# Routing next to its logits, partly summed chunk states, a halved spread of 1/den, and another order of the head

### What is the reference?

```python
def attention(x):                       # x: (4, 512, 128), after a layernorm
    q, k, v = split_heads(x @ qkv_w.T + qkv_b)
    q, k = relu(q) + 1e-6, relu(k) + 1e-6
    kv = cumsum(einsum('bhld,bhle->bhlde', k, v), axis=2)
    num = einsum('bhld,bhlde->bhle', q, kv)
    den = maximum(einsum('bhld,bhld->bhl', q, cumsum(k, axis=2)), 1e-6)
    return merge_heads(num / den) @ out_w.T + out_b

def ffn(x):                             # after a second layernorm
    vals, idx = top_k(softmax(x @ router_w.T), 2)
    return sum over experts e of weight(e) * (gelu(x @ w1[e].T) @ w2[e].T)

x = x + attention(layernorm(x))
x = x + ffn(layernorm(x))
```

### What does the change do?

Five things are moved or rewritten.

- Routing: steps 0 to 12 of batch b-2 come first in iteration b on VectorE, and steps 13 to 17 right behind the division, ahead of the residual. The rank matmuls follow `numerator(b - 1, 3)`. On GpSimd the first four scatters come ahead of the scale of the second layernorm.
- Chunk states: TensorE gives the sums up to each even chunk boundary, and each odd chunk by itself; VectorE adds these with two more operations and applies the head mask in two.
- 1/den: four matmuls of 64 rows each write into two banks, in place of four of 128 rows.
- Shared banks: q, ranks, counts, 1/den and logits use bank 6; transposes, k, the denominator and the states bank 7.
- Head: the weights of q, k and v have a semaphore of their own, x of batch 1 is loaded right after them, q is projected before k, and the statistics of batch 1 come before the q of batch 0.

```diff
 # loads (SyncE)
-            for dst, src in ((w_qkv, qkv_wT), (b_qkv, qkv_bT), (bv, v_b), (w_out, out_wT), (b_out, out_b), (w_rt, router_wT)):
+            for dst, src in ((w_qkv, qkv_wT), (b_qkv, qkv_bT)):
+                sp.dma_start(dst[:], src).then_inc(s_wq, 16)
+            sp.dma_start(x_tok[:, TB:2 * TB, :], x_v[1]).then_inc(s_x[1], 16)
+            for dst, src in ((b_v, v_b), (w_out, out_wT), (b_out, out_b), (w_rt, router_wT)):
                 sp.dma_start(dst[:], src).then_inc(s_wa, 16)
...
 # GpSimd
             front_scale(0)
+            front_scale(1)
             residual_bias(0)
-            front_scale(1)
             for b in range(B):
                 product(b)
                 if b + 1 < B:
                     residual_bias(b + 1)
-                if b >= 1:
-                    back_scale(b - 1)
                 if b >= 2:
                     for i in range(TB * TOPK // 2):
                         sort(b - 2, i)
+                if b >= 1:
+                    back_scale(b - 1)
...
+            sort(B - 2, 0)
+            sort(B - 2, 1)
             back_scale(B - 1)
-            for i in range(TB * TOPK):
+            for i in range(2, TB * TOPK):
                 sort(B - 2, i)
...
 # ScalarE, in iteration b
+                if b >= 2:
+                    back_exp(b - 2)
                 score_out(b, 1)
                 if b + 1 < B:
                     front_k(b + 1)
-                if b >= 2:
-                    back_exp(b - 2)
...
-                if b >= 1:
-                    back_x2T(b - 1)
                 if b + 1 < B:
                     keys_by_token(b + 1)
                 if b >= 1:
+                    back_x2T(b - 1)
                     back_logits(b - 1)
...
 # TensorE
             def front_v(b):
                 if b > 0:
-                    pe.wait_ge(s_den, b)
+                    pe.wait_ge(s_rdr, b)
...
             def chunk_states(b):
-                    for first, last, n in ((2 * t, 2 * t + 1, C), (2 * t + 1, CHUNKS - 1, P)):
+                    for first, last, n in ((TB - 1 + t, TB + t, C), (t, TB - 1, P)):
...
             def replicate_rden(b):
                 pe.wait_ge(s_rden, b + 1)
-                pe.wait_ge(s_set_dve, 5)
-                if b >= 2:
-                    pe.wait_ge(s_rt, ROUTE * (b - 2) + 14)
-                if b == B - 1:
-                    pe.wait_ge(s_tab, 1)
+                pe.wait_ge(s_set_dve, SET_SPREAD)
+                if b + 1 < B:
+                    pe.wait_ge(s_q, b + 2)
                 else:
-                    pe.wait_ge(s_q, b + 2)
-                for t in range(TB):
-                    mm = pe.matmul(ps[:, Y_B, P * t:P * t + P], spread_den[:, t].rearrange("p h e -> p (h e)"),
-                                   rden[:], start=True, stop=True)
+                    pe.wait_ge(s_x2, b)
+                for i in range(2):
+                    for r in range(2):
+                        mm = pe.matmul(ps[:, X_B + r, P * i:P * i + P],
+                                       spread_den[C * r:C * r + C, 2 * r + i].rearrange("p h e -> p (h e)"),
+                                       rden[C * r:C * r + C, :], start=True, stop=True)
...
             front_transpose(0)
+            front_q(0)
             front_k(0)
-            front_q(0)
...
                     numerator(b - 1, TB - 1)
+                if b == B - 1:
+                    count_rows(0)
+                if b >= 2:
+                    back_rank(b - 2)
                 if b + 1 < B:
                     front_transpose(b + 1)
...
                 numerator(b, 1)
-                if b == B - 1:
-                    count_rows(0)
-                if b >= 2:
-                    back_rank(b - 2)
+                replicate_rden(b)
+                score(b, 3)
                 if b + 1 < B:
                     front_v(b + 1)
-                replicate_rden(b)
-                score(b, 3)
+                    keys_by_token(b + 1)
+                numerator(b, 2)
                 if b >= 1:
                     back_transpose(b - 1)
                 if b + 1 < B:
-                    keys_by_token(b + 1)
-                numerator(b, 2)
+                    chunk_states(b + 1)
                 if b >= 1:
                     back_logits(b - 1)
-                if b + 1 < B:
-                    chunk_states(b + 1)
             numerator(B - 1, TB - 1)
-            back_out(B - 1)
             rows_in(0, 0, 0)
             rows_in(1, 1, 0)
-            up(0, 0)
+            back_out(B - 1)
             count_rows(1)
             back_rank(B - 2)
+            up(0, 0)
...
 # VectorE
             def states_out(b):
                 dve.wait_ge(s_stp, b + 1)
+                raw = ps[:, Y_B, 0:(CHUNKS - 1) * GW].rearrange("p (c w) -> p c w", w=GW)
+                dve.tensor_copy(odd[:], raw[:, TB:]).then_inc(s_odd, 1)
+                dve.wait_ge(s_odd, 2 * b + 1)
+                dve.tensor_tensor(odd[:], raw[:, 0:TB - 1], odd[:], ALU.add).then_inc(s_odd, 1)
...
-                                  .to_broadcast([P, CHUNKS - 1, G, GW]), heads, ALU.mult).then_inc(s_state, 1)
+                for src, first, last in ((raw[:, 0:TB], 0, TB), (odd[:], TB, CHUNKS - 1)):
...
+                    dve.tensor_tensor(by_group[:, first:last], src.unsqueeze(2).to_broadcast([P, n, G, GW]),
+                                      heads.unsqueeze(1).to_broadcast([P, n, G, GW]), ALU.mult).then_inc(s_state, 1)
...
+            front_norm(0)
+            dve.wait_ge(s_wq, 16 * QKV_WEIGHTS)
+            dve.tensor_scalar(bq_eps[:], b_qkv[:, 0:1], FEATURE_EPS, None, ALU.add).then_inc(s_set_dve, 1)
+            front_statistics(1)
             dve.wait_ge(s_wa, 16 * WEIGHTS)
...
             for b in range(B):
+                if b >= 2:
+                    route(b - 2, 0, 13)
                 states_out(b)
...
                 if b >= 1:
                     back_divide(b - 1)
                 if b >= 2:
-                    route(b - 2, 0, 13)
+                    route(b - 2, 13, ROUTE)
+                if b == B - 1:
+                    table(0, 0, 1)
                 if b >= 1:
                     back_x2(b - 1)
                     back_statistics(b - 1)
...
                 if b + 1 < B:
                     expand_q(b + 1)
-                if b >= 2:
-                    route(b - 2, 13, ROUTE)
                 if b == B - 1:
-                    table(0, 0, len(TABLE_STEPS[0]))
+                    table(0, 1, len(TABLE_STEPS[0]))
...
+            route(B - 2, 0, 13)
             back_divide(B - 1)
-            route(B - 2, 0, 13)
+            route(B - 2, 13, 15)
+            table(1, 0, 1)
             back_x2(B - 1)
             back_statistics(B - 1)
-            route(B - 2, 13, ROUTE)
+            route(B - 2, 15, ROUTE)
```

More of the change, by code:

```diff
@@ L113, in block_kernel @@
         b_qkv = sb("b_qkv", [P, 3])
-        bv = sb("bv", [P, TB * D])
+        b_v = sb("b_v", [P, D])
+        bv = sb("bv", [P, TB, D])
         bq_eps = sb("bq_eps", [P, 1])
@@ L140, in block_kernel @@
         v_exp = sb("v_exp", [P, 2, M * VW])
+        odd = sb("odd", [P, TB - 1, GW])
         states = sb("states", [P, 2, CHUNKS - 1, D])
@@ L232, in block_kernel @@
         ROUTE, RANKS_AT = 18, 256
-        WEIGHTS = 6
+        QKV_WEIGHTS, WEIGHTS = 2, 4
         KEYS_B, QUERIES_B, VALUES_B, K_TOK_B = 0, 1, NUM_B, NUM_B + 1
+        SET_V, SET_MASK, SET_BQ, SET_BV, SET_SPREAD, SET_ROWS, SET_ALL = 1, 3, 4, 5, 6, 7, 9
         LISTS = ["count", "up", "shift", "tiles_up", "tiles", "end", "at", "ahead", "begun", "behind", "clip", "start",
@@ L250, in counts @@
         def counts():
-            return ps[:, Y_B, 0:E]
+            return ps[:, X_B, 0:E]
         def v_diag(b):
@@ L258, in v_diag, with slot @@
                 "p m (r c) -> p m r c", c=GW)[:, :, :, 0:HD]
+        def slot(c):
+            return c // 2 - 1 if c % 2 == 0 else TB - 1 + c // 2
         def v_block(b, half, m, t, g):
@@ L284, in _ @@
             sp.dma_start(cst[:], const).then_inc(s_cst, 16)
-            for dst, src in ((w_qkv, qkv_wT), (b_qkv, qkv_bT), (bv, v_b), (w_out, out_wT), (b_out, out_b), (w_rt, router_wT)):
+            for dst, src in ((w_qkv, qkv_wT), (b_qkv, qkv_bT)):
+                sp.dma_start(dst[:], src).then_inc(s_wq, 16)
+            sp.dma_start(x_tok[:, TB:2 * TB, :], x_v[1]).then_inc(s_x[1], 16)
+            for dst, src in ((b_v, v_b), (w_out, out_wT), (b_out, out_b), (w_rt, router_wT)):
                 sp.dma_start(dst[:], src).then_inc(s_wa, 16)
-            for b in range(1, B):
+            for b in range(2, B):
                 sp.dma_start(x_tok[:, TB * b:TB * b + TB, :], x_v[b]).then_inc(s_x[b], 16)
@@ L459, in front_xT @@
                     act.wait_ge(s_vp, b)
-                act.copy(xnT[:], ps[:, X_B]).then_inc(s_xT, 1)
+                act.copy(xnT[:], ps[:, Y_B]).then_inc(s_xT, 1)
             def front_k(b):
                 if b == 0:
-                    act.wait_ge(s_wa, 16 * WEIGHTS)
```

(96 more changed lines are left out.)

36 lines of the change are left out of this document (13 added, 23 removed).

### Where does the old version spend its time?

The page is one execution under the profiler, slowest core; times in us unless marked ns, Lnnn a source line. Parts: engine busy times, 40 slices in busy tenths (PEclk is TensorE's granted clock), DMA queues, the critical chain, the costliest instruction groups (busy, mean ns, idle before and its releaser), DMA issues.

```text
span 210.4 us, 7736 instructions
## 1 busy us (share of the span) xinstructions
PE 170.3 (81%) x2779; PEld 135.2 (64%) x2780; DVE 112.6 (54%) x390; ACT 79.0 (38%) x154; POOL 98.5 (47%) x122
## 2 busy tenths in 40 slices
PE   7595699999999999396094859699999999999700
PEld 3252257657675765265093759598899999999600
DVE  6529038349279428876428472488454434444632
ACT  2031645547656621360042230734244434434200
POOL 5504500720703575377307761377776555445620
PEclk9969579999999979969559996999999999999975
DMA  6897000000000011011121220144333222226743
GB/s 195 236 415 324 0 3 5 3 3 3 8 3 3 17 54 44 0 43 54 38 51 54 63 67 27 50 113 131 88 92 94 75 72 57 66 61 185 201 133 117
DMA packets 18815, 17.07 MB, mean 81 GB/s; under 512 B 2637, under 2 KB 17231, under 8 KB 18528
## 3 DMA queue, kind: packets, MB, share of 16 engines
q1 hardware_dynamic: 15936, 12.15, 19.6%
q0 software_dynamic: 2272, 4.24, 6.1%
q10 hardware_dynamic: 576, 0.27, 0.4%
HBM read 10.83 MB, written 6.27 MB: 81 GB/s over the span
## 4 chain that ended last, share of the span: by engine, by line
PE 60%; DVE 13%; issue 9%; DMA 7%; POOL 4%; ACT 3%; SPq 2%; DVEq 1%; ACTq 0%; POOLq 0%
PE ps L875 16%; PE ps L809 14%; PE ps L690 5%; PE ps L664 4%; PE ps L641 3%; POOL sorted_rows L387 3%; PE ps L601 3%; PE ps L607 2%; PE ps L800 2%; PE ps L683 2%; PE ps L657 2%; DMA q_exp<-results 2%; DMA w_rt<-router_wT 1%; PE ps L754 1%; DMA results<-ys,dest 1%
## 5 line engine op out<-in xcount | busy, mean ns | idle before, releaser
L426 POOL DMA_INDIRECT results<-ys,dest x39 | 38.8, 994 | 28.8 <-DVE ys L1183 21.1
L875 PE MATMUL ps<-w,hid 128*128 x312 | 43.3, 283 | 3.8 <-ACT hid L561 2.3
L809 PE MATMUL ps<-xsT,w1e 128*128 128x128 f32 x312 | 43.9, 286 | 0.0
L387 POOL DMA_INDIRECT sorted_rows<-rows,slots x32 | 32.9, 1029 | 21.6 <-DVE rows L1070 13.0
L875 PEld LDWEIGHTS ps<-w,hid 128*128 128x128 f32 x312 | 38.9, 196 | 5.6 <-issue 5.4
L809 PEld LDWEIGHTS ps<-xsT,w1e 128*128 128x128 f32 x312 | 40.5, 203 | 0.0
L525 ACT COPY xsT<-ps 128x128 f32<-128x128 f32 x39 | 10.4, 266 | 59.4 <-PE ps L800 59.4
L1174 DVE COPY w1e<-w 128x512 f32 x39 | 16.9, 433 | 18.0 <-issue 9.3
L346 POOL TENSOR_SCALAR veps<-mv 128x4 f32<-128x4 f32 x8 | 2.6, 320 | 49.5 <-DVE mv L913 49.5
L561 ACT ACTIVATE hid<-ps 128x512 f32<-128x512 f32 x39 | 23.5, 602 | 5.8 <-PE ps L875 1.8
L1183 DVE TENSOR_SCALAR ys<-ps,xs 128x128 f32<-128x128 f32 x39 | 13.6, 348 | 19.5 <-PE ps L875 19.4
(11 more groups left out here) (132 smaller groups left out, 238.7 us busy)
## 6 DMA issues: line engine op xcount, KB each, us to landing
xs<-sorted_rows SPq DMA_DIRECT2D x39, 65.0 KB, 1.8
w<-w1T SPq DMA_DIRECT2D x1, 2048.0 KB, 10.2
w<-w2T SPq DMA_DIRECT2D x1, 2048.0 KB, 14.5
q_exp<-results SPq DMA_DIRECT2D x8, 256.0 KB, 4.2
x_tok<-x SPq DMA_DIRECT2D x4, 256.0 KB, 4.4
out<-x SPq DMA_DIRECT2D x4, 256.0 KB, 2.3
results<-ys,dest POOLq DMA_INDIRECT x39, 2.3
sorted_rows<-rows,slots POOLq DMA_INDIRECT x32, 2.5
```

The costliest lines, as they stand in the source:

```text
L387: pool.indirect_dma_start(out=sorted_rows[:, :], out_offset=bass.IndirectOffsetOnAxis(ap=slots[:, t, k:k + 1], axis=0), in_=rows[:, t, k, ...
L426: pool.indirect_dma_start(out=results[:, :], out_offset=bass.IndirectOffsetOnAxis(ap=dest[t][:, 0:1], axis=0), in_=ys[t][:], in_offset=Non ...
L809: mm = pe.matmul(ps[:, HID_B + t % 2, P * c:P * c + P], w1e[t % W1S][:, P * c:P * c + P], xsT[t % 2][:], start=True, stop=True)
L875: mm = pe.matmul(ps[:, RES_BS[t % 2], 0:D], hid[t % 2][:, P * c:P * c + P], w2[:, bass.ds(w + D * c, D)], start=(c == 0), stop=(c == HC - 1))
```

### How long did it take before?

| | |
|---|---|
| time, median of 3 runs | 211.59 us (211.56 to 211.66) |
| profiled execution | 212.25 us |
| its span in the trace | 210.4 us, mean granted TensorE clock 0.908 |
| TensorE busy | 170.3 us (81%) |
| VectorE busy | 112.6 us (54%) |
| GpSimd busy | 98.5 us (47%) |
| ScalarE busy | 79.0 us (38%) |

### What was expected?

TensorE was taken to bound attention, and batch 1's last scatter the start of the expert part. Gains of 13 us less 7 given back were summed to about 6.5 us faster: 205.0 us, range 200.0 to 210.0.

### Did it help?

Slower: a run takes 3.5% more time than it did.

The changed kernel took 218.88 us, the median of four runs (217.05 to 222.12), beside 211.57 us (210.28 to 211.66) for the kernel before. The ratio is 1.0352 with a 95% interval of 1.0272 to 1.0432: slower, where 6.5 us faster was forecast. Every kernel has some slower executions: the ratios leave them out (two of the four runs of the head alone remain), while the traces of the kernel before and of the runs with the projection moved, with both edits, with the head alone and with the scale first are of slower ones.

What follows compares the result with a forecast made beforehand.

Steps and rivals of the forecast that it cites:

- 13 us of gains: Path to batch 1's last scatter: head 3.2 and perhaps 1, states and 1/den 3.3, routing of batch 1 5.5 us.
- TensorE bounds attention: Attention: TensorE is the limit, almost gapless from 24 to 80 us.
- the first expert tile waits for batch 1's scatters: Start of the expert part: TensorE waits 5.7 us for batch 1's scattered rows, so the last scatter's start counts.
- 3.2 us and perhaps 1 more: Head: the 3.2 us wait for batch 1's normalised rows goes; splitting the weights' semaphore gives perhaps 1 us.
- Chunk states were to fall from 1.85 to 1.15 us: Each of three iterations: streaming 10 chunks instead of 16 cuts 1.85 us to about 1.15.
- The spread of 1/den nearly halved as forecast: Each of three iterations: 0.89 us should halve, since its row halves can run side by side.
- The routing of batch 1 itself: End of attention: from chunk states to routed rows, 12.7 us becomes about 7, a gain of 5.5 us.
- about 2 us: Iteration 2: ranks and the next transposes wait for routing and then longer states, giving back about 2 us.
- the wait that the forecast saw go: TensorE's 3.0 us wait for the table's count was to go, but off the path that counts.
- The scatters ahead of the layernorm scale: Iteration 2: four scatters at 1.27 us hold the rows and the copy of 1/den, giving back 3.4 us.
- The 1.7 us for the scale inside the next eight scatters: Iteration 3: the layernorm scale sits inside the scatters, giving back 1.7 us.
- Later shifts should pass on, since the expert part keeps its own order: After batch 1's last scatter: an earlier start there should carry through the expert part to the end.

Runs made afterwards that it cites:

- both edits: Changed kernel with routing back in its old place inside the iterations, and the last batch's output projection, counts and ranks ahead of the row transposes: ratio 0.9794.

### Why was the prediction wrong?

The change is 3.5% slower for two reasons that the runs separate. Routing was moved to where TensorE's order has to wait for it: with routing alone put back inside the iterations the ratio to the kernel before fell from 1.0352 to 1.0017, 7.1 us. And at the end of attention the first two row transposes were put ahead of the last batch's output projection: with those two lines alone put behind the projection and the ranks, it fell to 1.0076, 5.8 us. With both undone it was 0.9794. What the change does at its head (the loads of batch 1 and its statistics moved forward) is a gain, 0.9583 alone, and the two costs are larger than it. The forecast's own terms, 13 us of gains less 2, 3.4 and 1.7, make 5.9 us and not the 6.5 it used; that slip is small beside the miss.

Point by point:

- That TensorE bounds attention, and that the first expert tile waits for batch 1's scatters, was right. After the change TensorE still waited 5.4 us for those rows.
- The head was forecast at 3.2 us and perhaps 1 more. The front transposes of batch 1 started at 18.17 us and not 23.13, and alone the head kept its lead to the first expert tile (99.77 us against 105.22). This term was right in kind and too small.
- Chunk states were to fall from 1.85 to 1.15 us by their streamed columns. The trace shows 1.53 in iterations 1 and 2, and in iteration 0 hardly a gain (1.89 against 1.92 on the timelines): the streamed columns fell by three eighths, the time by a sixth, and the number of matmuls stayed (56 records). The spread of 1/den nearly halved as forecast, from 0.99 to 0.54 us between its start and that of the next matmuls. So the 3.3 us forecast for these two were about 2.0. VectorE paid for the states: 1.09 us became 1.5 to 1.9 (58.36 to 59.89 and 16.23 to 18.12 us in the chain after).
- The routing of batch 1 itself was forecast well: from the end of iteration 2's chunk states (78.57 us) to its routed rows (85.99) it took 7.4 us, where it had taken 12.7 and about 7 was forecast. It only started too late.
- The step that failed first is "about 2 us" for ranks and transposes that wait for routing and states in iteration 2. They waited 2.92 and 1.26 us. The term was taken from thirteen steps at 0.2 us, but two of them took 1.14 and 1.20 us, because GpSimd's product and residual ran just then (below). And the waits were priced by their length alone: TensorE's granted clock was 0.50 from 58.2 to 60.0 us and 0.61 from there to 65.9. The lead of 5.7 us at batch 2's transposes was a lag of 0.8 at batch 3's; 1.8 us of this were lost before these waits, in iteration 1, where the value projection waited 0.98 us for the copy of 1/den and the output projection took 1.85 us for 1.16, and the sum had nothing for either. The next keys, 62.81 us before, came at 65.89, 2.3 us of further loss with no wait in between; the output projection there took 2.08 us where it had taken 1.16.
- In iteration 3 the prediction had no new wait on TensorE. There were two: 0.83 us for the counts' input and 1.93 us of the output projection for VectorE's read of the counts, which stand in the same bank and now come ahead of the projection. They shared a bank before too, and there the spread of 1/den waited 3.04 us for the same read: the wait that the forecast saw go moved and shrank. The projection behind it ran at the slow clock, 2.05 us. By the Trainium skill, "PSUM — Partial Sum Buffer", section "PSUM bank collisions raise a hardware error", two engines must not use one bank in the same 32 partitions at once, even at different columns. By that, not the order could go but the sharing; no run here lets two engines into one bank or tried another bank.
- The scatters ahead of the layernorm scale were to give back 3.4 us. The wait of the value projection for the copy of 1/den was 1.78 us in iteration 2, about half of that. The 1.7 us for the scale inside the next eight scatters was about right: first to last start took 11.3 us and not 9.3. Putting the scale first again gained nothing (1.0378), since batch 1's scatters then start later.
- So the routed rows of batch 1 came 2.7 us earlier than before (85.82 against 88.56 us), where the sum had 7.6 us by then (13 less 2 less 3.4). The scatters took 2 us more, the last landed 4.17 us after its start where it took 2.44, and the first tile was 1.1 us late.
- "Later shifts should pass on, since the expert part keeps its own order" is the second step that failed: the diff itself puts the row transposes ahead of the last batch's output projection, `back_out(B - 1)`. The projection of batch 3 stood behind transposes that waited for DMA and started at 106.62 us, although its input was ready at 102.65. By the Trainium skill, "PSUM — Partial Sum Buffer", section "Engine vs sequencer instructions", matmuls start and complete in program order; the trace agrees, with the projection 0.27 us behind the second row transpose. The residual, the scale (also behind two scatters) and batch 3's rows followed, 3.8 us late at their transposes, and 4.8 at the end.

Not told apart: with both costs undone the kernel stands at 0.9794 (0.9722 to 0.9866), the head alone at 0.9583 (0.9461 to 0.9704). Some 2 points, about 4.5 us, may still lie in the chunk states, the bank order and the rest of the tail; the intervals just part, and no run split them. Within routing's 7.1 us, putting the states ahead of routing and the ranks behind the transposes won 3.8 us back (ratio 1.0174, 1.0075 to 1.0272); its interval touches that of the whole change, so this share is less sure than the whole.

### What carries over to other kernels?

When work moves earlier on one engine, look at the engine that consumes it: an in-order engine waits at the first instruction whose input is late, and everything ready behind it waits too. Ask of each moved line what stands behind it that was ready, above all behind a wait for DMA at a change of stage. A wait on TensorE can cost more than its length, as here where several us of matmuls at the low clock followed two waits of 4.2 us together; a gain that needs TensorE to be gapless is to be priced with both.

### What did the runs show of the hardware that was not expected?

The price of a wait on TensorE: in the changed kernel, behind waits of 2.92 and 1.26 us and with one of 1.78 us, the clock of the stretch from 53.2 to 79.5 us was 0.87 of full speed, where the same work before, gapless from 57.0 to 76.0 us, had 1.00. At 1.2 GHz instead of 2.4 the output projection took 2.08 and 2.05 us (1.16 before in both places), four transposes 1.11 us (0.63 to 0.70).

It is no rule for every wait. After the change the clock was 1.00 behind the wait of 2.01 us that ended at 18.17 us (18.2 to 25.4 us), and behind that of 1.78 us that ended at 73.66 (73.6 to 79.5). And before the change it fell to 0.57 from 76.0 to 80.0 us although TensorE was busy throughout and had not waited since 57 us; the scores there took 1.16 us. What decides, these runs do not show.

Small VectorE steps were held up by GpSimd. VectorE's timeline, after:

```profile
53.52 0.19 DVE L1043 TENSOR_REDUCE score_all<-score_all 128x4 f32<-128x32 f32 x1 [2.04 <-ACT score_all L527]
53.74 1.14 DVE L1045 TENSOR_TENSOR hit<-score_all 128x32 f32<-128x32 f32 x1
54.91 1.20 DVE L1047 TENSOR_TENSOR score<-hit,cst 128x32 f32<-128x32 f32 x1
56.14 0.19 DVE L1049 TENSOR_REDUCE best<-score 128x4 f32<-128x32 f32 x1
```

and GpSimd's beside it:

```profile
53.55 1.28 POOL L389 TENSOR_TENSOR prod<-qT,kcum 128x512 f32<-128x512 f32 x1
54.78 1.27 POOL L380 TENSOR_TENSOR x<-x_tok,b_out 128x512 f32<-128x512 f32 x1
```

The two steps, 0.19 us each where GpSimd is idle, ended at 54.88 and 56.11 us, just behind the ends of GpSimd's two operations at 54.83 and 56.05: 2.0 us of the 2.92 us for which the ranks waited. The kernel before had it too, in iteration 3: the first of these steps took 1.98 us from 80.34 us, beside a scatter and the product on GpSimd, and ended at 82.32, just behind the product (82.26). By the Trainium skill, "SBUF — State Buffer", section "Who interferes with whom", VectorE and GpSimd share a pair of ports as an exclusive lock, and an operation of VectorE with two inputs in SBUF contends with one of GpSimd that reads SBUF. The trace agrees for these two steps; the reduction just before them (53.52 us), with one input, kept its 0.19 us although GpSimd's product had begun at 53.55.

One scatter's landing took 4.17 us from its start; the last scatter of the same batch took 2.29 to 2.47 us in six other traces. Why this one was late is open.
